# Moving the second-level weight sums of a Strassen-like down projection out of the last stage

**Profiler page.** How to read it: one execution, slowest core, us unless ns; L and a number is a source line. 1 busy time by engine, 2 the same in 40 slices (tenths; PEclk the granted TensorE clock), 3 DMA queues, 4 the chain that set the end, 5 groups by cost and what they waited for, 6 DMA issues and landing times.

```text
span 3888.8 us, 49249 instructions; the slowest of 8 cores (3860.8 to 3888.8 us)
## 1 busy us (share of the span) xinstructions
PE 3484.4 (90%) x16960; PEld 1608.7 (41%) x16960; DVE 1940.9 (50%) x2361; ACT 1078.9 (28%) x1481; POOL 1285.3 (33%) x461
## 2 busy tenths in 40 slices
PE   6999899989999899999999999999968967784772
PEld 2444444444444344444444444444423423331331
DVE  0221111211366755555555555555546787658672
ACT  0232223222244333333333333333310000000013
POOL 0232324232000533333333333333355645534410
PEclk9999999999999999999999999999989988897986
DMA  9776777677455244444343333433345645575657
GB/s 170 149 170 150 171 137 166 144 166 145 118 176 190 75 135 126 127 126 126 126 127 126 125 125 125 125 125 125 125 149 175 198 140 176 166 240 141 200 172 253
DMA packets 283874, 586.42 MB, mean 151 GB/s; under 512 B 15984, under 2 KB 175984, under 8 KB 271216
## 3 DMA queue, kind: packets, MB, share of 16 engines
q1 hardware_dynamic: 278304, 532.93, 45.2%
q0 software_dynamic: 5328, 50.33, 8.7%
HBM read 474.15 MB, written 159.38 MB: 163 GB/s over the span
## 4 chain that ended last, share of the span: by engine, by line
PE 73%; DMA 8%; DVEq 7%; DVE 7%; SPq 4%; issue 1%; ACT 1%; POOL 0%; ACTq 0%; POOLq 0%
PE pb L971 39%; PE pb L850 10%; PE pb L855 10%; PE pb L1024 6%; PE pb L913 5%; DVE pa L1214 4%; DVEq L1276 3%; DMA wds<-wd 3%; DVEq L1264 2%; SPq L415 2%; DVEq L1216 1%; DMA y<-hrow 1%; DVE ct L1277 1%; DMA wset<-wa 1%; DMA uld<-u 1%
## 5 line engine op out<-in xcount | busy, mean ns | idle before, releaser
L1024 PE MATMUL pb<-wb,pa 128*128 128x512 fp8e4 x3136 | 718.9, 393 | 245.6 <-DVE ct L1256 122.5
L971 PE MATMUL pb<-xo,ao 128*128 128x512 f16 x4096 | 928.5, 380 | 8.0 <-DVE cc L1167 4.0
L971 PE MATMUL pb<-xt,ao 128*128 128x512 f16 x3072 | 707.5, 380 | 9.0 <-DVE xt L1140 9.0
L971 PEld LDWEIGHTS pb<-xo,ao 128*128 128x128 bf16 x4096 | 400.8, 98 | 495.0 <-issue 14.9
L1414 POOL TENSOR_TENSOR wb<-wb 128x8192 fp8e4<-128x8192 fp8e4 x28 | 438.7, 15681 | 470.3 <-PE pb L1024 423.6
L1024 PEld LDWEIGHTS pb<-wb,pa 128*128 128x128 f16 x3136 | 313.8, 101 | 650.6 <-issue 308.3
L850 PE MATMUL pb<-x_fm,wset 128*128 128x512 bf16 x2048 | 471.0, 385 | 54.1 <-DMA wset<-wa 27.4
L681 ACT ACTIVATE rr<-pb 128x512 f32<-128x512 f32 x384 | 229.2, 597 | 946.6 <-PE pb L971 923.0
L855 PE MATMUL pb<-wset,x_fm 128*128 128x512 bf16 x2048 | 461.8, 382 | 4.4 <-DMA wset<-wa 4.4
L971 PEld LDWEIGHTS pb<-xt,ao 128*128 128x128 bf16 x3072 | 300.8, 98 | 373.2 <-issue 12.8
L1381 POOL TENSOR_TENSOR ao<-ao 128x1024 bf16<-128x1024 bf16 x64 | 136.0, 2125 | 727.6 <-ACT ao L652 727.6
(11 more groups left out here) (108 smaller groups left out, 3125.1 us busy)
## 6 DMA issues: line engine op xcount, KB each, us to landing
stg<-wgu SPq DMA_DIRECT2D x256, 512.0 KB, 4.0
wds<-wd SPq DMA_DIRECT2D x128, 512.0 KB, 5.5
pod<-pp SPq DMA_DIRECT2D x64, 896.0 KB, 4.8
pa<-pod SPq DMA_DIRECT2D x28, 2048.0 KB, 11.9
tbd<-tb SPq DMA_DIRECT2D x32, 896.0 KB, 12.5
wb<-tbd SPq DMA_DIRECT2D x28, 1024.0 KB, 15.6
uld<-u SPq DMA_DIRECT2D x96, 256.0 KB, 5.4
wset<-wa POOLq DMA_DIRECT2D x8, 2048.0 KB, 36.2
```

Source lines behind the costliest of these rows:

```text
L971: mm = e.matmul(pb[4 * (g % 2) + bank][:, :], ao[u % 2][:, wk, kt * 128:(kt + 1) * 128], x[:, kt, :], start=start and kt == 0, stop=kt == ...
L1024: mm = e.matmul(pb[bank + j][:, :], pblk[:, kt, j * 128:(j + 1) * 128], wblk[:, kt, :], start=not more and kt == 0, stop=kt == 15, skip_gr ...
```

**Timings so far.**

| what | value |
|---|---|
| time, median of 3 runs | 3891.47 us (3889.24 to 3910.59) |
| the profiled execution, time | 3890.29 us |
| the profiled execution, span of the slowest core | 3888.8 us |
| TensorE matmuls, busy | 3484.4 us (90%) |
| VectorE, busy | 1940.9 us (50%) |
| ScalarE, busy | 1078.9 us (28%) |
| GpSimd, busy | 1285.3 us (33%) |
| granted TensorE clock, mean of the cores | 0.951 to 0.957 |
| DMA, mean | 151 GB/s |

**Computes.**

```python
x = layernorm(x + attention(x, Wq, Wk, Wv, Wb, Wo))
xq = activation_quant(rms_norm(x))          # rounded to -128..127, scaled back
g = silu(xq @ sign(W_g).T)                  # W_g, W_u: (8192, 2048)
u = xq @ sign(W_u).T
y = layernorm(x + (g * u) @ sign(W_d).T)    # W_d: (2048, 8192)
```

**Change tried.** GpSimd makes the inner level of weight sums too, for each pair of units, in the attention stage, in 4 instructions of 128 x 3584 elements. A pair is stored as 49 blocks, so that each of the 49 inner products finds its own weight block of 1 MB in DRAM, 8 KB in one piece for each partition. The last stage loads these 49 blocks through a ring of six buffers, and GpSimd does nothing there. The sums of a pair are written to DRAM in seven transfers, with pieces of 512 bytes. The units of signs use three buffers instead of two, and their order is changed so that a pair holds the two halves of the long dimension. At the start of the last stage most of the activations are loaded ahead of their last row block, the first activation sum is cut in two, and near the end four loads are issued earlier. The very first load of down weights waits until the first attention weights are in.

```diff
-    tbd = dram("tbd", [7, 2, 128, 16, 1024], F8)
+    tbd = dram("tbd", [7, 7, 128, 16, 512], F8)
...
-                     ("tb", [128, 2, 7, 1024], F8)])
+                     ("tb", [128, 3, 7, 1024], F8), ("ts", [128, 3, 7, 512], F8)])
...
+            def store_pair(k):
+
+                e.wait_ge(wd_sum, 12 * (k + 1))
+                i, j = (2 * k) % 3, (2 * k + 1) % 3
+                for n, src in enumerate((tb[:, i, :, 0:512], tb[:, j, :, 0:512], ts[:, 1, :, :], tb[:, i, :, 512:1024],
+                                         ts[:, 0, :, :], tb[:, j, :, 512:1024], ts[:, 2, :, :])):
+                    done = (tb_out[i], tb_out[j], ts_out, tb_out[i], ts_out, tb_out[j], ts_out)[n]
+                    e.dma_start(tbd[:, n, :, k, :].transpose([1, 0, 2]), src).then_inc(done, 16)
...
                 if s == 0:
+                    e.wait_ge(vb_in[0], 16)
                     load_wds(0)
...
+            def load_w(n):
+
+                if n >= 49:
+                    return
+                k = W_ORDER[n % 6]
+                e.dma_start(wb[k][:, :, :], tbd[OUTER_W[n // 7], n % 7, :, :, :]).then_inc(wb_in[k], 16)
...
             for o in range(6):
...
+                for k in range(7):
+                    e.wait_ge(iv_mm, 28 * o + 4 * k + 4)
+                    load_w(7 * o + k + 6)
+                    if k == 0:
+                        e.wait_ge(s_sum, 4 * o + 3)
+                        load_p(o + 1, "a11")
+                    elif k == 1:
+                        for i in range(4):
+                            store_tile(16 * o + i)
+                    elif k == 2:
+                        e.wait_ge(s_sum, 4 * o + 4)
+                        load_p(o + 1, "a12")
+                    elif k == 3:
+                        load_p(o + 1, "a21")
+                    elif k == 4:
+                        load_p(o + 1, "a22")
+                        for i in range(4, 8):
+                            store_tile(16 * o + i)
+                    else:
+                        for i in range(4 * k - 12, 4 * k - 8):
+                            store_tile(16 * o + i)
...
-                if unit >= 2:
-                    e.wait_ge(tb_out[unit % 2], 16 * (unit // 2))
+                if unit >= 3:
+                    e.wait_ge(tb_out[unit % 3], 32 * (unit // 3))
...
+            def inner_sums(k):
+
+                i, j = (2 * k) % 3, (2 * k + 1) % 3
+                b11, b12 = tb[:, i, :, 0:512], tb[:, i, :, 512:1024]
+                b21, b22 = tb[:, j, :, 0:512], tb[:, j, :, 512:1024]
+                n = 12 * k + 8
+                e.wait_ge(wd_sum, n)
+                if k > 0:
+                    e.wait_ge(ts_out, 48 * k)
+                e.tensor_tensor(ts[:, 0, :, :], b12, b11, op=ALU.subtract, saturate=False).then_inc(wd_sum, 1)
+                e.wait_ge(wd_sum, n + 1)
+                e.tensor_tensor(ts[:, 1, :, :], b22, ts[:, 0, :, :], op=ALU.subtract, saturate=False
+                                ).then_inc(wd_sum, 1)
+                e.tensor_tensor(b12, b22, b12, op=ALU.subtract, saturate=False).then_inc(wd_sum, 1)
+                e.wait_ge(wd_sum, n + 2)
+                e.tensor_tensor(ts[:, 2, :, :], ts[:, 1, :, :], b21, op=ALU.subtract, saturate=False
+                                ).then_inc(wd_sum, 1)
...
-            for o in range(7):
-                w_loaded(e, o, "b11")
-                w_loaded(e, o, "b12")
-                if o > 0:
-                    e.wait_ge(iv_mm, 28 * (o - 1) + 24)
-                w_sums(o, "t1", "b12", "b11")
-                w_loaded(e, o, "b22")
-                if o > 0:
-                    e.wait_ge(iv_mm, 28 * o)
-                e.wait_ge(w_sum, 4 * o + 1)
-                w_sums(o, "t2", "b22", "t1")
-                w_sums(o, "b12", "b22", "b12")
-                w_loaded(e, o, "b21")
-                e.wait_ge(iv_mm, 28 * o + 8)
-                e.wait_ge(w_sum, 4 * o + 2)
-                w_sums(o, "b21", "t2", "b21")
```

More of the change, by code:

```diff
@@ L46 @@
 OUTER_END = {1: (0, 0), 4: (1, 1), 5: (0, 1), 6: (1, 0)}
-INNER = (("a11", "b11", 0, False), ("a12", "b21", 4, False), ("s2", "t2", 0, True), ("a21", "b12", 0, True),
-         ("s1", "t1", 4, False), ("a12", "b22", 0, False), ("a22", "b21", 4, False))
+INNER = (("a11", 0, False), ("a12", 4, False), ("s2", 0, True), ("a21", 0, True), ("s1", 4, False),
+         ("a12", 0, False), ("a22", 4, False))
+W_ORDER = (0, 4, 5, 1, 2, 3)
 TILES = ((0, 0), (1, 1), (0, 1), (1, 0))
@@ L147, in build @@
         qk, k_tok, u_tok, sig, att = A["qk"], A["k_tok"], A["u_tok"], A["sig"], A["att"]
-        state, o_sb, wds, tb = A["state"], A["o_sb"], A["wds"], A["tb"]
+        state, o_sb, wds, tb, ts = A["state"], A["o_sb"], A["wds"], A["tb"], A["ts"]
         B = place([("wo_hi", [128, 8, 2048], BF16), ("xo0", [128, 4, 8, 512], F16), ("wo_lo", [128, 8, 2048], BF16),
@@ L185, in build @@
         L = place([("hrow", [128, 2, 2048], F32), ("_l1", [128, 2, 16, 512], F8), ("_l2", [128, 3, 16, 512], F16),
-                   ("_l3", [128, 2, 16, 512], F8), ("hl", [128, 4, 1024], F32)])
+                   ("_l3", [128, 2, 16, 512], F8), ("hl", [128, 8, 1024], F32)])
         hrow, hl = L["hrow"], L["hl"]
@@ L215, in build @@
         wd_sum = sem("wd_sum")
-        tb_out = [sem(f"tb_out{i}") for i in range(2)]
+        tb_out = [sem(f"tb_out{i}") for i in range(3)]
+        ts_out = sem("ts_out")
         wo_in = [sem(f"wo_in{i}") for i in range(3)]
@@ L251, in build @@
         wb_in = [sem(f"wb_in{i}") for i in range(6)]
+        p31_in = [sem(f"p31_in{i}") for i in range(2)]
         s_sum = sem("s_sum")
-        w_sum = sem("w_sum")
         iv_mm = sem("iv_mm")
@@ L267, in build @@
         hr_out = [sem(f"hr_out{i}") for i in range(2)]
-        hl_in = [sem(f"hl_in{i}") for i in range(4)]
+        hl_in = [sem(f"hl_in{i}") for i in range(8)]
         y_made = sem("y_made")
-        hl_out = [sem(f"hl_out{i}") for i in range(4)]
+        hl_out = sem("hl_out")
         PLACE = []
         pl = dict(a11=0, a12=1, a21=2, a22=3, s1=4, s2=5)
-        wl = dict(b11=0, b21=1, b12=2, b22=3, t1=4, t2=5)
         for _ in range(7):
-            PLACE.append((pl, wl))
+            PLACE.append(pl)
             pl = dict(a11=pl["a11"], a12=pl["s2"], a21=pl["a21"], a22=pl["s1"], s1=pl["a12"], s2=pl["a22"])
-            wl = dict(b11=wl["b11"], b21=wl["t2"], b12=wl["b12"], b22=wl["t1"], t1=wl["b22"], t2=wl["b21"])
         def p_place(o, name):
-            return pa[PLACE[o][0][name]]
-        def w_place(o, name):
-            return wb[PLACE[o][1][name]]
+            return pa[PLACE[o][name]]
         def p_loaded(e, o, name):
-            k = PLACE[o][0][name]
-            n = sum(PLACE[i][0][a] == k for i in range(o + 1) for a in ("a11", "a12", "a21", "a22"))
+            k = PLACE[o][name]
+            n = sum(PLACE[i][a] == k for i in range(o + 1) for a in ("a11", "a12", "a21", "a22"))
             e.wait_ge(pa_in[k], 16 * n)
[L293 to L296, removed]
         def blk_of(r):
@@ L331, in load_ob @@
                 if b == 0:
-                    e.wait_ge(tb_out[0], 256)
-                    e.wait_ge(tb_out[1], 256)
+                    for i in range(3):
+                        e.wait_ge(tb_out[i], 32 * (11, 11, 10)[i])
+                    e.wait_ge(ts_out, 48 * 16)
                 if b >= 2:
@@ L365, in sync_program @@
                 for _ in range(UNITS.get(s, 0)):
-                    store_tb(n_out)
+                    if n_out % 2 == 1:
+                        store_pair(n_out // 2)
                     n_out += 1
@@ L404, in sync_program, with load_p, load_last @@
                         n_stg += 1
-            def load_p(o, name):
+            def load_p(o, name, lo=0, hi=16):
                 nt, kh = int(name[1]) - 1, int(name[2]) - 1
[L409 to L415, removed]
+                k = PLACE[o][name]
+                e.dma_start(pa[k][:, lo:hi, :], pod[OUTER_P[o], nt, :, kh * 16 + lo:kh * 16 + hi, :]
+                            ).then_inc(pa_in[k], 16)
+            def load_last(name):
+                nt = int(name[1]) - 1
+                e.dma_start(p_place(0, name)[:, 15, :], pod[0, nt, :, 31, :]).then_inc(p31_in[nt], 16)
+            def load_w(n):
[3 more added lines that the diff above has]
+                e.dma_start(wb[k][:, :, :], tbd[OUTER_W[n // 7], n % 7, :, :, :]).then_inc(wb_in[k], 16)
             def load_tile(i):
@@ L460, in load_hl @@
             def load_hl(i):
[L461 to L464, removed]
+                e.dma_start(hl[:, i, :], acc["h22"][i // 4, i % 4, :, :]).then_inc(hl_in[i], 16)
             def store_y(i):
@@ L476, in store_y @@
                                     ).then_inc(ct_out[slot], 16)
-                e.dma_start(y_h[row, 1024:2048], hl[:, j, :]).then_inc(hl_out[j], 16)
+                e.dma_start(y_h[row, 1024:2048], hl[:, i, :]).then_inc(hl_out, 16)
+            e.wait_ge(gm, 128)
+            load_w(1)
+            load_w(2)
```

(95 more changed lines are left out.)

10 lines of the change are left out of this document (removed).

**Outcome.** The edit cost 0.71% of the run time.

The changed kernel takes 3933.78 us (median of 15 runs; the kernel before, on the same chips, 3914.01 us). The ratio is 1.0071 with a 95% interval of 1.0044 to 1.0098: slower by 0.7%.

The account below looks back on a forecast made before the run. The prediction took TensorE's idle 245.6 us in the last stage, half of it behind VectorE, held by GpSimd's sums, as the loss to cut: 3,891 - 170 - 10 - 25 + 5 = 3,691 us, predicted as 3,690, range 3,620 to 3,775 us.

Parts of the forecast that it names:

- 205 us gained in the last stage: Last stage: 170 us of idle time, 10 us of matmul time and 25 us in the last rows saved.
- TensorE's idle time: Last stage: 170 us taken off the 245.6 us that TensorE is idle around its 3,136 matmuls.
- the matmuls' own busy time: Last stage: denser work brings the matmul's share (718.9 us for 3,136) back by some 10 us.
- The last rows: End of the last stage: another 25 us gained through earlier loads and a free VectorE.
- The reason given: Last stage: VectorE stands still while GpSimd's weight sums run, its queue held for 14.8 us at a time.
- the 75 us for each outer product: Last stage: VectorE's work after the change, about 75 us against some 100 us of matmuls, closing most waits.
- 49 MB of weights instead of 28: Last stage: heavier loads on DMA, already half busy, leave some idle time; 170 of 245.6 us is taken off.
- the charge of 5 us for the attention stage: Attention stage: 5 us lost for VectorE's mask work beside GpSimd's sums and for the smaller pieces of the stores.
- The way to be slower that the prediction named: Pair's sums and stores hold ScalarE's signs 15 us or more per pair, DMA starves last product; chance of slower 0.03.
- its total of 3,926 us: Kernel time if the strongest way to be slower came: 240 us lost against 205 gained.

**Why the prediction was wrong.**

The forecast was 3,690 us, from 205 us gained in the last stage and 5 us lost in the attention. The kernel became slower by 0.7%.

**The last stage was forecast well.** Its length from first matmul to end fell by 225.6 us (1034.9 to 809.3) against 205 foreseen. Of TensorE's idle time 193 us went (245.6 to 52.4), where 170 were foreseen; the matmuls' own busy time fell by 28 us (718.9 to 690.5), where 10 were foreseen, as the granted clock rose from 0.87 to 0.97 of full while they ran with fewer gaps. The last rows, foreseen with 25 us, gave 5.5 (from the last matmul's start to the end 73.9 us before, 68.4 after). The reason given was right too: VectorE stood still beside GpSimd's sums. (Its own work was less than the 75 us for each outer product that the forecast took: 362.75 us in the stage, 52 for each.) With 112 short sums put back into that stage on a buffer of their own, the adds from SBUF went from 690 to 2,003 ns and the stage's matmuls took 96 us longer, of the 220 us that had been gained between their first and last start. The share of the new order of loads in the rest wasn't measured. The Trainium skill has the rule for it, in "SBUF — State Buffer", section "Who interferes with whom": a VectorE instruction with both inputs in SBUF contends with a GpSimd one that reads SBUF, and one with at most one input there, outside the modes that use two ports, does not. The trace agrees: 14.45 us against 0.68 us beside the same GpSimd sums.

**DMA did not take back much.** The forecast feared that 49 MB of weights instead of 28 would leave idle time. The DMA share in that stage rose from 0.58 to 0.82, and TensorE waited 21.9 us for loads of activations and 1.8 us for weights.

**The step that failed is the charge of 5 us for the attention stage, given for VectorE and the smaller pieces of the stores, with nothing for those who wait for the new sums.** It measured 284.9 us (the output projection began at 1316.7 us instead of 1031.8). The step asked whether GpSimd had room, and whether its sums would hold VectorE. Both answers were right: GpSimd was busy for 692 of 1317 us, and when it did 64 sums of that size with nobody waiting (zeros were stored in place of the inner sums), the stage ended at 1007.7 us and the kernel took 3636.69 us. What was not asked is who waits for the end of a sum. The four sums of a pair, one after the other, take 26 us. SyncE, which issues in program order, waited for them 493.3 us in all (150.4 us for the outer sums before), with the pair's seven stores (about 15 us of issuing in the mean) and then the next loads of down weights behind that wait. ScalarE's signs stand among its copies for the attention, so a late load stopped the copies too (331.0 us of waiting for these loads, 71.2 before), and TensorE with them (234.1 us, 5.8 before). The Trainium skill says in "PSUM — Partial Sum Buffer", section "Engine vs sequencer instructions", that ScalarE's queue is strictly first in, first out; the trace agrees: a sign waited until 533.50 us for its load, and the state copy behind it ran at 534.94 us, when TensorE had stood for 19.57 us. About 44 us more came from the stage's large matmuls, which were busy for 977.2 us instead of 932.8 while the granted clock was 0.87 instead of 0.98 of full.

**The main cause of the outcome is thus the wait for the inner sums, not their work:** the attention ended at 1316.7 us with the sums waited for and at 1007.7 us with as many that nobody waited for. It has two limbs. With three of the next four loads issued ahead of the pair's stores, the attention ended 121 us earlier (1195.4 us) and the kernel took 3812.52 us; a wait of 182.0 us for a free buffer of signs had then come up where 220 us of waiting for loads had gone, since a pair's stores, which free the buffers, also come behind the sums (SyncE still waited for them at all 16 pairs). With the older buffer's stores issued first as well, it ended another 112 us earlier (1083.6 us), and the kernel took 3712.77 us, 0.9512 of the kernel before. Of the rest, about 52 us, 32 are longer matmuls at a lower granted clock (0.95 instead of 0.98); what is behind it was not tested.

**The way to be slower that the prediction named was the one that came.** It had the pair's sums and stores hold ScalarE's signs by 15 us or more for each of 16 pairs, 240 us in all, and gave it too small a chance. The size was right (285 us, about 18 for each pair). The route was mostly another one: the late loads (331.0 us of waiting), not the stores' buffers (37.7 us in the changed kernel). Its other half, that DMA starves the last product, did not happen. So its total of 3,926 us came close to the 3933.78 us measured partly by luck: the loss was larger than its 240 us, and so was the gain (225.6 us instead of 205).

**The small pieces of the stores are a side cost, but not a small one.** In pieces of 3,584 bytes instead of 512 the kernel took 3882.78 us and the attention ended at 1250.0 us, 67 us earlier (82 us in the median of the cores), as SyncE needed some 88 us instead of 240 to issue the stores; with the same small pieces, but without the inner sums, it ended at 1029.3 us. In these runs they cost something only where the stores stand behind the sums and the loads behind the stores. The forecast had them inside its 5 us.

**What to carry to other kernels.**

Before moving work to an engine with idle time, ask who waits for its last result, and what stands behind that wait in each queue that works in program order: here 26 us of sums on an engine half idle cost 18 us of TensorE for each pair, because a load that had nothing to do with them was issued behind the wait. Issue prefetches ahead of any wait for slow work, and where a slow chain frees buffers, free the oldest first. A GpSimd sum from SBUF can hold a VectorE instruction with both inputs in SBUF for nearly its full length (14.45 us beside a sum of 15 us): move such sums to a stage where VectorE reads PSUM.

**What the runs showed of the hardware.**

- VectorE's add of two SBUF inputs (128 x 512, f32) took up to 14.45 us beside a GpSimd sum of about 15 us and 0.69 us right behind it; adds with one input in PSUM took 0.68 us beside the same sums. The hold works both ways: a GpSimd sum of 8,192 elements took 14.7 us while VectorE was idle and about 18.9 us beside two activation sums of VectorE, which took 14.02 and 18.71 us instead of 4.42. What it took longer is about the length of one such activation sum.
- GpSimd subtracts fp8 at 1.83 ns for each element of a partition (6.56 us for 3,584).
- SyncE needed about 8.4 us to issue a pair's seven stores of 448 KB in pieces of 512 bytes (498.0 to 506.4 us), 0.4 to 1.6 us for each. Over the stage the 112 issues took some 240 us, the longest 38.99 us; in pieces of 3,584 bytes they took some 88 us, none over 1.67 us. A load of 512 KB in the same queue took 0.33 us in the median, but 0.67 to 1.48 us right behind the stores. Why single issues took tens of us isn't shown.
- Stores of the same bytes from `tb` landed in 4.4 us (pieces of 3,584 bytes) instead of 6.4 us (512 bytes), in the median, beside other transfers.
